# Statistics of three layer norms taken inside the stage that finishes X

## The diff under test

The tiles of the statistics, `k.st` and `k.mv`, now live for the whole program. A new helper, `group_stats`, takes the statistics of one group. The first and the third attention call it behind each addition of a group to X; the second attention calls it for a group behind the addition of the following group, and for the last group at the end. `norm_stats` is gone from the start of the second attention, of the second FFN and of the routing; there, ACT (in the second attention first DVE) begins without waiting for it. The third attention still takes its own statistics.

```diff
@@ setup @@
+    k.st, k.mv = s("st", [P, NT, 6]), s("mv", [P, NT, 2])
...
+def group_stats(nc, link, k, j0, n):
+
+    for j in range(j0, j0 + n):
+        ins = nc.vector.bn_stats(k.st[:, j, :], k.X[:, j, :])
+    link(ins)
+    for j in range(j0, j0 + n):
+        ins = nc.vector.bn_aggr(k.mv[:, j, :], k.st[:, j, :])
+    link(ins)
...
 def norm_root(nc, act, k, var, log, rstd, ready, logged, done, i=0):
-    act.wait_ge(ready, i + 1)
+    if ready is not None:
+        act.wait_ge(ready, i + 1)
...
@@ l1_attention, add(i) on DVE @@
                     ins = nc.vector.scalar_tensor_tensor(k.X[:, j0 + j, :], acc[:, j, 0:C], rd[:, 4 + j:5 + j],
                                                          k.X[:, j0 + j, :], ALU.mult, ALU.add)
                 ins.then_inc(z.out_rdy, 1)
+                dve.wait_ge(z.out_rdy, i + 1)
+                group_stats(nc, link, k, j0, n)
...
@@ l2_attention, DVE @@
-            norm_stats(nc, link, k.X, st, mv, z.st_rdy)
-            dve.wait_ge(z.st_rdy, 1)
-
...
+def add_groups(nc, dve, link, k, first, ps, done):
     for i, (j0, n) in enumerate(GROUPS):
         dve.wait_ge(ps, i + 1)
         x = k.X[:, j0:j0 + n, :].rearrange("p j c -> p (j c)")
         nc.vector.tensor_tensor(x, x, k.bank[:, first + i % 2, 0:n * P], ALU.add).then_inc(done, 1)
+        if i:
+            dve.wait_ge(done, i)
+            group_stats(nc, link, k, *GROUPS[i - 1])
+    dve.wait_ge(done, len(GROUPS))
+    group_stats(nc, link, k, *GROUPS[-1])
...
@@ l2_ffn and l3_route @@
-            norm_root(nc, act, k, mv[:, :, 1], tmp[:], rstd[:], z.ve, z.lnv, z.rstd)
+            norm_root(nc, act, k, mv[:, :, 1], tmp[:], rstd[:], None, z.lnv, z.rstd)
...
-            norm_stats(nc, link, k.X, st, mv, z.ve)
...
@@ l3_attention, "proj" on DVE @@
                     nc.vector.tensor_tensor(o, o, bank[:, first_bank(("proj", x)), 0:n * P], ALU.add).then_inc(z.x_out, 1)
+                    dve.wait_ge(z.x_out, x - NU // 2 + 1)
+                    group_stats(nc, link, k, j0, n)
```

More of the change, by code:

```diff
@@ L1067, in l2_attention @@
     with ExitStack() as ctx, stage(
-            nc, "link st_rdy ve lnv rstd a2_rdy z_rdy tr_ps tr_sb qk_ps v_sb hl_rdy stored loaded v_ps v_rdy ones id_rdy s_ps mx "
+            nc, "link ve lnv rstd a2_rdy z_rdy tr_ps tr_sb qk_ps v_sb hl_rdy stored loaded v_ps v_rdy ones id_rdy s_ps mx "
                 "parts rt_ps rt_sb rows st_ps p_rdy pv den rden on_rdy o_ps x_rdy x_out h_rdy") as (block, z):
         t = tiles(nc, ctx, "l2_attention_")
-        st, mv, tmp, rstd = t("st", [P, NT, 6]), t("mv", [P, NT, 2]), t("tmp", [P, 2, NT]), t("rstd", [P, 2, NT])
+        mv, tmp, rstd = k.mv, t("tmp", [P, 2, NT]), t("rstd", [P, 2, NT])
         ve = t("ve", [P, 2, NT])
@@ L1327, in _ @@
             dve.wait_ge(z.x_rdy, 2)
-            add_groups(nc, dve, k, 6, z.o_ps, z.x_out)
-def add_groups(nc, dve, k, first, ps, done):
+            add_groups(nc, dve, link, k, 6, z.o_ps, z.x_out)
+def add_groups(nc, dve, link, k, first, ps, done):
     for i, (j0, n) in enumerate(GROUPS):
@@ L1343, in l2_ffn @@
     OUT = (32, 36)
-    with ExitStack() as ctx, stage(nc, "link ve lnv rstd z_rdy x_rdy") as (block, z):
+    with ExitStack() as ctx, stage(nc, "link lnv rstd z_rdy x_rdy") as (block, z):
         t = tiles(nc, ctx, "l2_ffn_")
-        st, mv, tmp, rstd = t("st", [P, NT, 6]), t("mv", [P, NT, 2]), t("tmp", [P, NT]), t("rstd", [P, NT])
+        mv, tmp, rstd = k.mv, t("tmp", [P, NT]), t("rstd", [P, NT])
         Z = t("Z", [P, NT, C])
@@ L1797, in l3_route @@
     with ExitStack() as ctx, stage(
-            nc, "link ve lnv rstd a_rdy tr_ps tr_sb lg_ps exp_in exp_out m_rdy cnt routed saved") as (block, z):
+            nc, "link lnv rstd a_rdy tr_ps tr_sb lg_ps exp_in exp_out m_rdy cnt routed saved") as (block, z):
         t = tiles(nc, ctx, "l3_route_")
-        st, mv, tmp, rstd = t("st", [P, NT, 6]), t("mv", [P, NT, 2]), t("tmp", [P, NT]), t("rstd", [P, NT])
+        mv, tmp, rstd = k.mv, t("tmp", [P, NT]), t("rstd", [P, NT])
         aT = t("aT5", [P, T])
```

## What the kernel has to compute

```python
x = x + _L0_conv_ref(_gn(x), ...)                      # (8, 48, 48, 128) float32: 8 images of 2304 tokens
x = _L1_conv_ref(x, Wb, Wc, Wd, gamma)                 # attention over all tokens, gamma * out + x
t = _to_tokens(x)
t = t + _L2_attn_ref(_ln_t(t), ...)                    # windows of 256 tokens, 8 heads of 32
t = t + _L2_ffn_ref(_ln_t(t))                          # a shift of small integers, elementwise
t = t + _L3_attn_ref(_ln_t(t), ...)                    # causal, 8 heads of 16
t = t + _L3_ffn_ref(_ln_t(t), ...)                     # 8 experts, the best 2 of each token

def _ln_t(v, eps=1e-05):
    m = jnp.mean(v, axis=-1, keepdims=True)
    s = jnp.var(v, axis=-1, keepdims=True)
    return (v - m) / jnp.sqrt(s + eps)
```

## Baseline

| what | value |
|---|---|
| median of 3 runs | 9962.65 us (9936.14 to 9964.27) |
| profiled execution | 9933.83 us, span 9932.1 us |
| mean granted clock of PE | 0.878 |
| busy: PE, DVE, ACT, POOL | 7573.5, 6666.4, 4574.4, 2943.2 us (76, 67, 46, 30%) |
| one `bn_stats`, 576 in all | 276 ns median |
| one `bn_aggr`, 576 in all | 149 ns median |
| addition of 4 tiles (L1336, L1764), 32 each | 687 ns median |

### Its profile

One profiled execution on the slowest core, in us unless ns is written; L12 is line 12 of the kernel. 1 busy time (PEld: TensorE's weight loads), 2 busy tenths in 40 slices (PEclk: granted clock), 3 DMA queues, 4 the chain that ended last, 5 costly groups with the idle time before them and its releaser, 6 DMA issues. The chain is left out here.

```text
span 9932.1 us, 119201 instructions
## 1 busy us (share of the span) xinstructions
PE 7573.5 (76%) x42302; PEld 3659.1 (37%) x42302; DVE 6666.4 (67%) x12455; ACT 4574.4 (46%) x7374; POOL 2943.2 (30%) x2091
## 2 busy tenths in 40 slices
PE   5787778797787967877786977879678777869574
PEld 2352235422353223523354223532235232532353
DVE  5867686585956777576866858667775868668213
ACT  3543544354543635435544545436454355435321
POOL 4700164002801056001730028010560027300332
PEclk9987899888997989978998889879899789988897
DMA  2010000100010000100001000100001000010125
GB/s 90 1 49 1 12 19 1 49 1 20 10 31 19 1 30 1 50 1 15 15 1 49 1 26 1 44 7 1 24 1 49 1 12 10 1 49 1 31 59 185
DMA packets 144629, 240.38 MB, mean 24 GB/s; under 512 B 38379, under 2 KB 109974, under 8 KB 137464
## 3 DMA queue, kind: packets, MB, share of 16 engines
q1 hardware_dynamic: 108944, 199.01, 7.1%
q0 software_dynamic: 16512, 24.07, 0.8%
q10 hardware_dynamic: 18560, 9.44, 0.3%
HBM read 136.31 MB, written 122.79 MB: 26 GB/s over the span
## 5 line engine op out<-in xcount | busy, mean ns | idle before, releaser
L1735 DVE TENSOR_REDUCE l_attention_mx<-bank 128x1 f32<-128x512 f32 (+3 forms) x2880 | 1746.7, 657 | 489.5 <-PE bank L1585 245.8
L1678 ACT ACTIVATE l_attention_pr<-bank 128x1024 f32<-128x1024 f32 (+3 forms) x1856 | 1402.6, 798 | 902.6 <-PE bank L1599 894.9
L720 POOL TENSOR_TENSOR l_scan_hc<-l_scan_state,l_scan_cbc 128x960 f32<-128x960 f32 (+1 forms) x640 | 1357.0, 2136 | 141.0 <-DVE l_scan_state L697 133.5
L628 PE MATMUL bank<-l_scan_hc,cf 128*128 128x480 f32 (+1 forms) x2560 | 1137.4, 564 | 16.5 <-POOL l_scan_hc L720 16.5
L1582 PE MATMUL bank<-l_attention_K,l_attention_Q 48*128 48x512 f16 (+3 forms) x3200 | 1077.9, 400 | 86.4 <-DVE l_attention_mx L1735 64.7
L697 DVE TENSOR_TENSOR_SCAN l_scan_state<-bank,l_scan_end,l_scan_u 128x480 f32<-128x480 f32 (+1 forms) x1024 | 1119.2, 1145 | 7.1 <-ACT bank L665 7.1
L1701 POOL TENSOR_SCALAR_AFFINE_SELECT l_attention_pr<-l_attention_pr 128x256 f32<-128x256 f32 x576 | 232.9, 408 | 2581.5 <-ACT l_attention_pr L1678 2577.0
L1599 PE MATMUL bank<-l_attention_Q,l_attention_K 51*128 51x512 f16 (+3 forms) x3712 | 784.0, 344 | 63.4 <-DMA l_attention_Q<-l_attention_rows 35.8
L1613 PE MATMUL bank<-l_attention_pr,l_attention_V 128*32 128x512 f32 (+3 forms) x7424 | 814.6, 513 | 0.0
L644 ACT ACTIVATE l_scan_cbc<-bank 128x480 f32<-128x480 f32 (+1 forms) x640 | 354.7, 554 | 816.6 <-POOL l_scan_hc L720 624.8
L958 PEld LDWEIGHTS bank<-l_attention_V,l_attention_pr 128*128 128x128 f32 x5184 | 691.9, 194 | 54.8 <-ACT l_attention_pr L996 3.2
(11 more groups left out here) (355 smaller groups left out, 12337.9 us busy)
## 6 DMA issues: line engine op xcount, KB each, us to landing
dram_parts<-l_attention_hl SPq DMA_DIRECT2D x64, 576.0 KB, 10.8
l_attention_Q<-dram_parts SPq DMA_DIRECT2D x48, 576.0 KB, 7.3
l_attention_K<-dram_parts SPq DMA_DIRECT2D x48, 576.0 KB, 7.9
dram_y<-dram_zero SPq DMA_DIRECT2D x16, 1152.0 KB, 8.0
l_combine_y<-dram_y SPq DMA_DIRECT2D x8, 2304.0 KB, 17.0
dram_buf<-A SPq DMA_DIRECT2D x10, 1188.0 KB, 13.9
l_expert_xe<-dram_buf SPq DMA_DIRECT2D x48, 247.5 KB, 3.1
X<-in_x SPq DMA_DIRECT2D x16, 576.0 KB, 8.3
```

The source lines that it names most:

```text
L628: ins = nc.tensor.matmul(o, k.cst("ident"), hc[:, q % LAG, h, 0:w], start=False, stop=n == DS - 1)
L720: nc.gpsimd.tensor_tensor(hc[:, s % LAG, :, 0:w], state[:, s % LONG, :, 0:w], mid(cbc[:, s % RING, 0:w], NH2), ALU.mult).then_inc(z.hc_rdy, 1)
L1678: nc.scalar.activation(pr[:, at:at + 2, c0:c0 + w], bank[:, 2 * (e % 2):2 * (e % 2) + 2, c0:c0 + w], ACT.Exp).then_inc(z.p_rdy, 1)
L1735: nc.vector.tensor_reduce(mx[:, units[u][0], h0:h0 + 2 * nh - 1:2, j, m0 // GN], bank[:, first_bank((what, x)), 0:nh * n * P].rearrange("p ...
```

## A guess before measuring

Bound around the change by a serial chain: last addition, barrier, DVE statistics, ACT root. 4.9 - 1.0 = 3.9 us per image, 31 over 8, gives 9931 from 9962.65; with a lower start, 9927 us, range 9898 to 9954.

## On the chip

Run time stayed within half a per cent, up by 0.19%.

The change makes the kernel slightly slower: 9981.7 us median (9969.6 to 10000.2, 19 runs) against 9964.2 us (9936.1 to 9973.5, 19 runs), a ratio of 1.0019 with a 95% interval of 1.0012 to 1.0026. The profiled execution has a span of 9982.8 us at a mean granted clock of 0.871, against 9932.1 us at 0.878.

What follows compares the result with a forecast made beforehand.

Steps and rivals of the forecast that it cites:

- The gain at the starts of the stages: Second attention, FFN and routing starts: ACT's idle time behind its table load is saved, 3.80, 3.69 and 3.69 us, 11.2 per image.
- The tails at the ends: Ends of the attentions: the last group's statistics stand in the open behind first and third, 1.3 us each with waits.
- The two boundaries: First attention to second attention, and third attention to routing: gains of 2.5 and 2.4 us after the added statistics.
- The prediction's starting time: Whole kernel before the change: median 9962.65 us looked a little high, as the profiled execution took 9933.83 us.
- The second attention brings nothing: Second attention's end: DVE falls behind the projection, statistics end 3.6 us later against 3.69 us gained at the FFN.
- the inner groups: Inside first and third attention: other groups' statistics mostly vanish in DVE's idle time, leaving 1 us of PE stall per image.
- 4.9 gained: Boundaries behind first and third attention: 4.9 us gained per image, before subtracting 1.0 us of PE stall.
- The strongest way to the other side: First and third attention: 1.3 us bubbles reach PE in full at three groups each, 8 us per image, ending near 9988 us.

## Afterwards

### Why the prediction was wrong

The forecast was 9927 us, 0.4% faster; measured was 0.19% slower. The main cause of the measured outcome is the first attention. There the statistics of a group stand on DVE in front of row maxima that PE is waiting for, PE waits for them in full, and behind one of the three waits its clock falls for a while. With that part put back alone the kernel took 9948.3 us, a ratio of 0.9991 to the kernel before, against 1.0019 with the whole change. With that part alone, as a cost and without its saving, it took 10016.7 us, a ratio of 1.0066. With the same statistics taken in the same stage, but after the last row maxima, the stage fell from 158.9 to 153.3 us for each image and the kernel to a ratio of 0.9999.

Point by point:

- **The gain at the starts of the stages was sized rightly.** The prediction took ACT's idle time behind its table load, 3.80, 3.69 and 3.69 us, in place of the 4.9 us that the statistics took. The FFN became 3.69 us shorter (217.5 to 188.0 us over eight images), and at the other two the root comes 3.9 and 3.7 us sooner behind the table load's start. The routing as a whole became only 2.95 us shorter, and two of its eight images ran at half clock throughout. ACT's root begins 1.30 us after the table load does. The Trainium skill, on the page "ScalarE: Activation LUTs", section "What ACT_TABLE_LOAD costs", gives about 1283 ns for the load and 1380 ns more for a drain at a switch to a different set. The trace agrees with the first (1.28 us). In front of these three stages the kernel loads the set that it had loaded before, so no switch is made here, and the next instruction starts 0.02 us behind the load.
- **The tails at the ends were sized rightly.** Forecast were 1.3 us for a group of 4; the trace has 0.87 and 0.38 us and the waits. The two boundaries gain 2.4 and 2.2 us from the last addition to the root, where 2.5 and 2.4 were said.
- **The prediction's starting time was a little low.** It took the median of three runs, 9962.65 us, as somewhat high, since the profiled execution took 9933.83 us, and said 4 us less. Over 19 runs the median is 9964.2 us; it was the profiled execution that was quick.
- **The second attention brings nothing, as forecast.** An addition with a group's statistics takes 1.92 us on DVE, the projection on PE feeds one every 1.8, and the statistics of the last three groups stand almost wholly behind the old end. With this part alone the second attention grew by 3.7 us, the FFN shrank by 3.7 and the kernel's ratio was 1.0002.
- **The step that failed is the one on the inner groups**: "most of it should vanish in DVE's idle time; I take 1 us of PE stall for each image", for both attentions together. In the first attention alone it is 5.5 us: 0.95 behind the first addition, 3.09 behind the second and 1.46 behind the third, 44 us over eight images. Put in place of the 1 us it turns 4.9 gained into 0.6 lost for each image. The error was to read DVE's idle time as a mean over the stage. DVE is idle for 46% of the first attention (82.5 us busy of 151.8), but not behind an addition. There the addition itself takes 1.5 us with its two small instructions, four reductions follow without a gap, and PE has only two banks to run ahead in. One look at the timeline behind an addition shows it. PE's wait for row maxima in this stage went from 0.7 us to 4.7 in the second image, and came back to 1.2 when the statistics were moved.
- **A term was missing: the clock.** Behind the wait at the second addition the granted clock stood at 0.5 for a while, and PE's busy time in the stage grew from 133.49 to 135.44 us with the same 925 matmuls; with the statistics moved behind the row maxima it was 133.49 again. That is how a wait of 1.53 us comes to cost 3.09: 1.45 at the wait and 1.64 at half clock. In the second attention a step to half clock 118 us into the stage made six of the eight images 163.2 to 163.5 us long, where the two without it took 161.6; about 10 us in all. With the 0.6 us lost for each image (5 us) these make some 15 of the 17.5 us between the medians, by rows of one profile. What sets off the step in the second attention is not shown: with the statistics of the first attention moved five of eight images had it, without them one, and the kernel before none.
- **In the third attention the same step was nearly right, as far as the runs show.** It has three banks, and 308 of its 360 row maxima are taken before the first addition comes. With its part alone, in the images where the clock's steps were the same, the first three groups' statistics cost under 0.2 us, and the fourth's hold up a copy in the last unit: in the two of them where the clock agreed to the end, the last addition comes 0.5 and 1.0 us later. With the last group's statistics the stage was 2.0 and 2.5 us longer there. The strongest way to the other side that the prediction named, bubbles that reach PE in full in both attentions, thus held for one of the two. Its 9988 us is close to the 9981.7 measured, but by another sum: it had 8 us of cost for each image from both, where 5.5 came from the first.
- **What stays open.** The third attention of the changed kernel took 381.9 us for each image, against 376.7 in the one profile of before, and most of that arises before its first addition, in code that the change doesn't touch. Two other kernels without statistics in it took 379.4 and 378.1 us, the four kernels with them 381.9 to 382.3, and how much of that difference is theirs is not shown. From 142 to 194 us into the stage of the second image the granted clock was 1.0 throughout before, and 0.80 on average after. Why the steps fall as they do was not settled. It did not turn the sign: with the third attention's part alone the kernel was 7 us faster by the medians, with an interval of the ratio from 17 us faster to 1 us slower, where the prediction had 19 us faster for it.

### What to carry to other kernels

Work moved off a stage boundary into another engine's stream is free only if that engine is idle just where it is put. Read the timeline at that place: if what another engine waits for follows without a gap, the place has no slack, however low the engine's busy share is. Look for a stretch of the same stage in which nobody waits for the engine; here the 18 us between the fourth addition and the last, when all row maxima are taken, held the same statistics at almost no cost: the stage took 153.3 us against 151.7 without any, and 1.3 of that are the last group's. And where the receiving stage is a pipeline fed at the engine's own pace, as the second attention's projection is, the work only changes sides of the barrier.

### What the runs showed of the hardware

A wait of 1.53 us on PE was followed once by a half clock and once not: behind the second addition of the first attention the granted clock was 0.50 for the 3 us shown, and behind the third, with the same wait, it stayed at 1.0. So the same stall cost 3.09 us in one place and 1.46 in the other. The stage took 158.8 to 158.9 us in all eight images, so this is no accident of one image, and with the first attention's part alone it took 158.8 to 158.9 us as well.

The kernel before spreads over 39 us, 9927.3 to 9965.9 us in 25 runs, and the spread goes with the mean granted clock, 0.878 at the quick end and 0.873 to 0.874 at the slow one. Within one profile its third attention took 374.2 us in four of eight images and 378.2 to 380.5 in the other four, with the same instructions. Differences of a few us in one profile of a stage like this are not evidence; the first attention, with 151.7 to 151.8 us in all eight images, is.
